# Bias term of the first attention's output projection: from 64 one-column products in block 28 to a row of 64-row products in block 27

## The edit

The bias term was 64 products of a 128 x 128 weight with a vector of one column, in block 28, six pieces in a step. It is now a row: for each half of 512 outputs and each half of 64 contraction rows, 8 products with a one-column weight (`BV`) and 512 moving columns of `WO0`; the two halves `("B", 0)` and `("B", 1)` run side by side on the two halves of the array's rows. That makes 16 pieces of two products each in block 27, two in each of steps 4 to 11, behind the bound (`GB`) of block 27. VectorE copies the row to SBUF (`BROW`, in the place of `QS`). SyncE writes it to a row of `den`, reads it back as columns into `BO2` early in block 28, and VectorE adds `BO` in block 30. The table of ternary steps (`PIECES`) stays; in block 27, 8 of its 10 steps now come before the take-out of the bias row and 2 behind it, and in block 28 no take-out stands ahead of its 8 steps.

```diff
--- before.py
+++ after.py
@@ -177,6 +177,7 @@
     WTB = [at(f"WTB{i}", 1024, BF16, R_WTB + 2048 * i) for i in range(3)]
     QS = at("QS", T, BF16, R_QS)
     KS = at("KS", T, BF16, R_QS + 4096)
+    BROW = at("BROW", 1024, F32, R_QS)
     WQP = [at(f"WQP{i}", 1024, BF16, R_WP + 2048 * i) for i in range(2)]
     WKP = [at(f"WKP{i}", 1024, BF16, R_WP + 4096 + 2048 * i) for i in range(2)]
     WV = [at(f"WV{i}", 8 * 512, BF16, R_WV + 8192 * i) for i in range(2)]
@@ -554,6 +555,7 @@
     s_s = sem("s_s")
     s_exp = sem("s_exp")
     s_pv = sem("s_pv")
+    d_bo = sem("d_bo")
     p_half = sem("p_half")
     p_turn = sem("p_turn")
     af_mm = sem("af_mm")
@@ -637,8 +639,8 @@
             row += [("V", 4 * pr + j) for j in range(4)]
         if b in (7, 23):
             row = [("T", b // 16)] + row
-        if b == 28:
-            row = [("B", 0)]
+        if b == 27:
+            row += [("B", 0), ("B", 1)]
         FILL.append(row)
     FBASE = [sum(len(r) for r in FILL[:b]) for b in range(NB + 1)]
 
@@ -650,7 +652,7 @@
         steps = sum(PIECES[b - b % 16:b])
         SLABS.append(64 * (b // 16) + min(steps, 32) + max(0, steps - 32) // 2)
 
-    TURNS = [sum(k in ("K", "Q", "V", "NK", "NQ") for k, _ in r) // 2 for r in FILL]
+    TURNS = [sum(k in ("K", "Q", "V", "NK", "NQ", "B") for k, _ in r) // 2 for r in FILL]
 
 
     BIG2 = {2: 2, 3: 3, 4: 3, 5: 4, 6: 4, 9: 3, 10: 3, 11: 2, 12: 4, 13: 4}
@@ -663,10 +665,10 @@
             plan = {2: 2, 6: 2, 9: 2, 12: 2}
         elif "V" in kinds:
             plan = {2: 2 if "T" in kinds else 1, 3: 2, 4: 3, 5: 3, 6: 4, 7: 4, 10: 4, 11: 4, 12: 4, 13: 4}
-        elif "GB" in kinds:
+        elif "B" in kinds:
+            plan = {2: 1, **{kt: 2 for kt in range(4, 12)}}
+        else:
             plan = {2: len(kinds)}
-        else:
-            plan = {kt: 6 for kt in range(2, 13)} if kinds else {}
         PLAN.append(plan)
 
     def pieces_before(b):
@@ -676,7 +678,8 @@
         share = []
         for j, (k, a) in enumerate(row):
             share.append({("K", 0): 4, ("K", 2): 3, ("Q", 0): 3, ("Q", 2): 3, ("NK", 2): 1, ("NQ", 0): 1,
-                          ("NQ", 2): 1}.get((k, a), (3, 0, 4, 0)[a % 4] if k == "V" else 0))
+                          ("NQ", 2): 1}.get((k, a), (3, 0, 4, 0)[a % 4] if k == "V" else
+                         4 if (k, a) == ("B", 0) else 0))
         share.append(2 if share and row[-1][0] == "V" else 0 if row and row[0][0] in ("K", "Q") else 1)
         upto = [PIECES[b] * sum(share[:j + 1]) // sum(share) for j in range(len(share))]
         return [n - m for n, m in zip(upto, [0] + upto)]
@@ -837,6 +840,10 @@
                 if kind == "V":
                     return e.matmul(px, x0s(c, a * 128, 128)[r:r + 64, :],
                                     WV[1][r:r + 64, c * 512:(c + 1) * 512], start=first, stop=last)
+                if kind == "B":
+                    return e.matmul(px[0:1, :], BV[r:r + 64, c:c + 1],
+                                    WO0[r:r + 64, c * 1024 + a * 512:c * 1024 + a * 512 + 512],
+                                    start=first, stop=last)
                 if kind in ("NK", "NQ"):
                     return e.matmul(px, BLK[r:r + 64, :],
                                     (KS if kind == "NK" else QS)[r:r + 64, a * 512:(a + 1) * 512],
@@ -854,7 +861,7 @@
                 for j, (kind, a) in enumerate(FILL[b]):
                     n = FBASE[b] + j
                     px = pool[:, (j % 2) * 512:(j % 2) * 512 + 512]
-                    if kind in ("K", "Q", "V", "NK", "NQ"):
+                    if kind in ("K", "Q", "V", "NK", "NQ", "B"):
 
                         if a % 2 == 1:
                             continue
@@ -865,6 +872,9 @@
                             e.wait_ge(d_wqk[nx % 2], 32 * (nx // 2 + 1))
                         if kind == "V" and a == 0:
                             e.wait_ge(d_wv[1], 16)
+                        if kind == "B":
+                            e.wait_ge(d_wo0, 16 * NFC)
+                            e.wait_ge(d_bv, 16)
                         if kind in ("NK", "NQ"):
                             e.wait_ge(n_sq, 2 * nx - (1 if kind == "NK" else 0))
                         parts = range(1) if kind in ("NK", "NQ") else range(NFC)
@@ -895,17 +905,6 @@
                         e.wait_ge(t_tot, a + 1)
                         e.matmul(px[:, 0:1], ONES_F[:, :], RS1[:, :],
                                  start=True, stop=True).then_inc(af_mm, 1)
-                    else:
-                        e.wait_ge(d_wo0, 16 * NFC)
-                        e.wait_ge(d_bv, 16)
-                        for fc in range(NFC):
-                            for c in range(NFC):
-                                m = e.matmul(px[:, fc:fc + 1],
-                                             WO0[:, c * 1024 + fc * 128: c * 1024 + fc * 128 + 128],
-                                             BV[:, c:c + 1], start=(c == 0), stop=(c == NFC - 1))
-                                if fc + c < 2 * NFC - 2:
-                                    yield
-                        m.then_inc(af_mm, 1)
                     yield
 
             scores(0)
@@ -1031,8 +1030,7 @@
                     e.tensor_scalar_mul(THRV[:, 1:2], THRV[:, 0:1], -1.0)
                     e.drain()
                 else:
-                    e.tensor_add(BO2[:, :], px[:, 0:8], BO[:, :]).then_inc(f_ev, 1)
-                    e.drain()
+                    e.tensor_copy(BROW[0:1, a * 512:(a + 1) * 512], px[0:1, :]).then_inc(f_ev, 1)
 
             for b in range(NB):
                 if b > 0:
@@ -1041,6 +1039,10 @@
                     normalize(b - 3)
                 if b > 1:
                     reciprocals(b - 2)
+                if b == 30:
+                    e.wait_ge(d_bo, 32)
+                    e.tensor_add(BO2[:, :], BO2[:, :], BO[:, :])
+                    e.drain()
                 if b < 28 and b % NT in (1, 2):
                     nx = b // NT + 1
                     dst, src = (KS, KP[nx % 2]) if b % NT == 1 else (QS, QP[nx % 2])
@@ -1147,6 +1149,14 @@
                             ).then_inc(d_rb[b % 2], 16)
 
             for b in range(NB):
+                if b == 28:
+
+                    e.wait_ge(f_ev, FBASE[28])
+                    e.dma_start(dram["den"][NB - 1:NB, :], BROW[0:1, :]).then_inc(d_bo, 16)
+                    e.wait_ge(d_bo, 16)
+                    e.dma_start(BO2[:, :], dram["den"][NB - 1].rearrange("(f p) -> p f", p=128),
+                                allow_slow_non_contiguous=True).then_inc(d_bo, 16)
+                    e.wait_ge(d_bo, 32)
                 e.wait_ge(po_ev, b + 1)
                 e.dma_start(dram["den"][b:b + 1, 0:512], TU[b % 3][64:65, 0:512]).then_inc(d_dn, 16)
                 e.dma_start(dram["den"][b:b + 1, 512:1024], TU[b % 3][0:1, 512:1024]).then_inc(d_dn, 16)
```

## The computation

```python
def _L0_attn_ref(x, Wqkv, bqkv, Wo, bo):      # H = 16 heads of 64
    qkv = x @ Wqkv.T + bqkv
    q, k, v = jnp.split(qkv.reshape(b, n, H, -1).transpose(0, 2, 1, 3), 3, axis=-1)
    attn = jax.nn.softmax(jnp.einsum('bhqd,bhkd->bhqk', q, k) / scale, axis=-1)
    out = jnp.einsum('bhqk,bhkd->bhqd', attn, v).transpose(0, 2, 1, 3).reshape(b, n, -1)
    return out @ Wo.T + bo

x = x + _L0_attn_ref(_layernorm(x), ...)          # <- here
x = x + _L0_ffn_ref(_layernorm(x), ...)           # ternary weights, GELU
x = x + _L1_attn_ref(_layernorm(x), ...)          # Taylor feature map, causal
x = x + _L1_ffn_ref(_layernorm(x), ...)           # dequantised weights, SwiGLU
```

## The kernel as it stood

| what | value |
|---|---|
| median of 3 runs | 2205.0 us (2204.48 to 2209.01) |
| profiled execution, its own time | 2207.6 us |
| its span on the slowest core | 2206.1 us |
| spans of cores 0 to 7 | 2206.1, 2192.6, 2199.8, 2186.1, 2206.0, 2191.6, 2203.4, 2180.0 us |
| mean granted TensorE clock of cores 0 to 7 | 0.983, 0.986, 0.990, 0.991, 0.982, 0.987, 0.986, 0.991 |
| TensorE busy (core 0) | 2068.5 us, 94% of the span |
| ScalarE busy | 1103.5 us, 50% |
| VectorE busy | 884.3 us, 40% |

### One profiled run, no edit

One profiled execution on the slowest core, in us unless ns is written; L12 is line 12 of the kernel. 1 busy time (PEld: TensorE's weight loads), 2 busy tenths in 40 slices (PEclk: granted clock), 3 DMA queues, 4 the chain that ended last, 5 costly groups with the idle time before them and its releaser, 6 DMA issues.

```text
span 2206.1 us, 33332 instructions; the slowest of 8 cores (2180.0 to 2206.1 us)
## 1 busy us (share of the span) xinstructions
PE 2068.5 (94%) x11464; PEld 894.2 (41%) x11464; DVE 884.3 (40%) x1194; ACT 1103.5 (50%) x1213; POOL 183.7 (8%) x296
## 2 busy tenths in 40 slices
PE   3999899889989999999999999999999999999999
PEld 1444444444433344444444443323223444444444
DVE  4555767666655640111111266634444331111111
ACT  1398898899889241222313127888893321001100
POOL 1111112221212000000000000000000000110001
PEclk8999999999989999999999999999999999999999
DMA  8346546674656655656574401212011944954437
GB/s 100 66 133 178 139 133 169 183 188 142 195 180 206 163 127 145 148 147 140 153 153 96 77 1 31 66 39 40 16 35 35 121 64 71 144 76 76 71 53 110
DMA packets 311726, 243.11 MB, mean 110 GB/s; under 512 B 207760, under 2 KB 273296, under 8 KB 311440
## 3 DMA queue, kind: packets, MB, share of 16 engines
q0 software_dynamic: 112448, 147.87, 32.2%
q1 hardware_dynamic: 199120, 93.12, 17.3%
HBM read 270.83 MB, written 25.69 MB: 134 GB/s over the span
## 4 chain that ended last, share of the span: by engine, by line
PE 77%; ACT 8%; DMA 3%; DVE 3%; issue 3%; DVEq 1%; ACTq 0%; SPq 0%; POOL 0%; POOLq 0%
PE S L1687 15%; PE G L1218 10%; PE S L1206 10%; PE G L1713 7%; PE G L820 6%; PE G L1467 6%; ACT P L945 6%; PE G L845 4%; PE S L1442 4%; PE S L796 3%; PE G L1423 2%; ACT PA L1536 2%; PE S L1174 2%; PE G L1489 1%; PE S L1311 1%
## 5 line engine op out<-in xcount | busy, mean ns | idle before, releaser
L945 ACT ACTIVATE P<-S,NEGC 128x1024 bf16<-128x1024 f32 x512 | 543.6, 1112 | 67.6 <-PE S L796 59.7
L820 PE MATMUL G<-P,V 64*128 64x512 bf16 x2040 | 392.8, 385 | 49.2 <-ACT P L945 40.4
L1536 ACT ACTIVATE PA<-S,CB 128x1024 bf16<-128x1024 f32 (+1 forms) x320 | 297.8, 987 | 56.4 <-PE S L1442 53.5
L1725 ACT ACTIVATE MASK<-S 128x512 bf16<-128x512 f32 x96 | 57.4, 598 | 365.1 <-PE S L1687 365.0
L1230 ACT ACTIVATE HID<-S,B 128x512 bf16<-128x512 f32 x128 | 86.9, 686 | 281.9 <-PE S L1206 281.6
L820 PEld LDWEIGHTS G<-P,V 64*128 64x128 bf16 x2040 | 124.6, 93 | 250.5 <-issue 222.8
L1218 PE MATMUL G<-HID,W2S 128*128 128x512 bf16 x1024 | 221.7, 379 | 4.5 <-ACT HID L1230 4.5
L1206 PE MATMUL S<-XL,W1S 128*128 128x512 bf16 x1024 | 222.5, 379 | 0.2 <-issue 0.2
L796 PE MATMUL S<-QP,KP 64*128 64x512 bf16 x1024 | 204.9, 383 | 1.1 <-PEq L537 1.1
L1687 PE MATMUL S<-XL,WGS 128*128 128x512 bf16 x768 | 182.8, 381 | 3.0 <-DMA WUS<-wu 2.8
L1467 PE MATMUL G<-PA,V 128*128 128x512 bf16 (+3 forms) x640 | 176.2, 358 | 6.8 <-DVE PA L1585 4.4
(11 more groups left out here) (183 smaller groups left out, 2023.8 us busy)
## 6 DMA issues: line engine op xcount, KB each, us to landing
WSL<-w POOLq DMA_DIRECT2D x128, 512.0 KB, 5.4
W1S<-w1b SPq DMA_DIRECT2D x32, 1024.0 KB, 5.4
W2S<-w2b SPq DMA_DIRECT2D x32, 1024.0 KB, 6.7
WGS<-wg POOLq DMA_DIRECT2D x12, 1024.0 KB, 9.0
WDS<-wd POOLq DMA_DIRECT2D x16, 768.0 KB, 8.6
WUS<-wu POOLq DMA_DIRECT2D x11, 1024.0 KB, 13.5
RB<-rden SPq DMA_DIRECT2D x64, 128.0 KB, 4.3
w1b<-WTB POOLq DMA_DIRECT2D x32, 256.0 KB, 3.6
```

Of the source, the lines that this page charges most:

```text
L820: m = e.matmul(G[b % 2][:, aa * 512:(aa + 1) * 512], V0[r:r + 64, v0:v0 + 128], P[i % 4][r:r + 64, aa * 512:(aa + 1) * 512], start=(kt == ...
L945: e.activation(P[i % 4][:, :], S[:, (i % 2) * 1024:(i % 2) * 1024 + 1024], AF.Exp, bias=NEGC[pr % 2][:, 0:1]).then_inc(s_exp, 1)
L1536: e.activation(P1[i % 4].rearrange("p (a f) -> p a f", a=2)[:, :, off:512], S[:, (i % 2) * 1024:(i % 2) * 1024 + 1024].rearrange("p (a f) ...
```

## On the chip

New time over old: 0.9964, so close to no change.

| | before | after |
|---|---|---|
| median of 14 runs each, taken together | 2209.24 us | 2201.39 us |
| ratio after to before | | 0.9964, 95% interval 0.9950 to 0.9977 |
| profiled execution, its own time | 2207.6 us | 2196.66 us |
| its span on the slowest core | 2206.1 us (core 0) | 2195.1 us (core 4) |
| mean of the eight spans | 2195.7 us | 2188.5 us |

The kernel is faster by 0.36%, about 8 us. Four of the 14 runs of either kernel were disturbed (2233 us or more, the cores of one die at a lower clock after the change); the ratio leaves them out, and the medians of the other ten are 2208.5 and 2200.1 us. After the change the cores' spans are 2188.3, 2194.4, 2180.5, 2194.1, 2195.1, 2180.0, 2191.1 and 2184.4 us.

What follows compares the result with a forecast made beforehand. ScalarE was taken to set the pace in attention blocks without fill. Core 0 loses 12 us in block 28, pays 1.5 in block 27, gains about 10; core 2 as slowest leaves 7: 2198.5 us, from 2191 to 2206.

Steps and rivals of the forecast that it cites:

- block 28 loses a wait and a half-clock stretch: Block 28, core 0: twelve exponentials take 24.49 us instead of 12.3; without products and pool wait, about 12 us go.
- block 27 pays a little: Block 27: 16 added pieces, two a step, cost 0.19 us more a step, 1.5 us for eight steps.
- The strongest way to the other side: Blocks 27 and 28: one-column weights drop TensorE's clock, steps run at about 1.9 us, time 2210 us; slower had 0.12.
- The slowest core: Kernel end: moves from core 0's 2206.1 us to core 2's 2199 or so, keeping 7 us of core 0's 10.

## Afterwards

### Why the prediction was right

The prediction was that block 28 loses a wait and a half-clock stretch, that block 27 pays a little, and that the time falls by 6.5 us to 2198.5 us. The kernel became faster by 0.36% (0.23 to 0.50%), from 2209.24 to 2201.39 us. A block is 16 steps of the first attention, here measured from its first exponential to that of the next block.

**Main cause: shown.** In block 28, near the end of the first attention, the first piece of the bias term asked for a PSUM pool that VectorE had not emptied yet. TensorE stood still for 1.2 to 3.7 us. On five of eight cores in the profiled execution its granted clock fell to half, on four of them while it still stood and on the fifth as it went on, and with the 64 products of one column in the block it stayed at half until 1.0 to 4.1 us behind the last of them. Block 28 took 25.3 us in the mean of the cores and takes 16.4 us after the change. Kernels with the wait alone (63 of the 64 products left out) and with the products alone (begun four steps later, when the pool is free) show that neither is enough:

| block 28, us, mean of eight cores | no wait | wait |
|---|---|---|
| no products | 16.4 (the change) | 19.3 |
| the 64 products | 18.1 | 25.3 (the kernel before) |

Together they cost 8.9 us, alone 1.7 and 2.9: the missing 4.3 us, a mean over the five cores whose clock fell and the three whose clock did not, go with the half clock that lasts. With the wait alone the clock came back within 7 us on each of the six cores where it fell; with wait and products it stayed at half for 20.5 to 23.9 us on each of the five, while the profile showed TensorE busy for 5.00 of 5.00 us. The Trainium skill, "TensorE: Matmul & The Clock Gate", section "What's actually happening", says that an idle stretch throttles the clock and a busy one releases it. The first half agrees with this trace, which shows the fall inside the wait; the second does not, if the profile's busy time is taken for busy, since more than 20 us of it at 0.50 did not release the clock, and here the measurement decides. Why these products keep it down stays open.

**Place or form.** The prediction named both the removed products and the removed wait, without parting them. The new form was not what counted: the old products moved to block 27 gave 0.9957 of the time before (0.9939 to 0.9974), as much as the whole change, and the row of 64-row products put back into block 28, wait and all, gave 0.9985 (0.9968 to 1.0002). Nor was the move to another block needed: the old products left in block 28, begun four steps later and with VectorE's own work put ahead of their result, gave 0.9956 (0.9934 to 0.9978). What the two kernels with the full gain share with the change is that TensorE waits for no pool and that most of VectorE's own steps come ahead of its wait for the result.

**The strongest way to the other side** was that the clock would fall in block 27 too, under the one-column weights. It did not: 1.00 on all cores in blocks 27 and 28.

**A term mis-sized.** The prediction gave the row's eight steps in block 27 0.19 us each, 1.5 us together; block 27 grew by 2.5 us (17.6 to 20.1 us). The estimate came from a stretch of projections with two pieces a step on average, 1.21 us a step, but that average mixes steps without pieces and steps with several. A projection's step with just two pieces, five pairs of products, took 1.07 us on core 0 before, from scores to scores:

```profile
570.65 0.39 PE L796 MATMUL S<-QP,KP 64*128 64x512 bf16 x2
...
571.72 0.40 PE L796 MATMUL S<-QP,KP 64*128 64x512 bf16 x2
```

There the pairs follow at 0.22 us; with the row most follow at 0.31 us, and the step takes 1.48 us with TensorE full. Eight such steps are some 3.6 us over steps of 1.02 us; block 27 grew by less, because a short stop of ScalarE (small operations for the constant that its exponentials subtract), which had made the block 1.2 us longer than one without pieces, now costs nothing: three steps across it, 630.55 to 634.97 us on core 4, take 4.42 us, no more than three others. Why the row's pairs follow more slowly was not taken apart.

**A term left out.** The prediction gave the stretch behind the attention, from the start of its last exponential to the first product of the FFN (the tail), no part. It shortened by 2.9 us in the mean, from 71.7 to 68.8 us. Before, VectorE waited for the bias term (18.28 us on core 0), did its steps on the FFN's ternary weights late, and copied the last block of the attention out of PSUM 3.2 us after the last exponential (0.8 after the change), so the output projection started later. With the old products begun late in block 28 (no wait of TensorE, clock full) this copy came 3.5 us after, the tail stayed at 71.4 us, and the gain was only 0.20% (0.07 to 0.34%); when the ternary steps were also put ahead of the wait for the bias term, the copy came 0.8 us after, the tail was 69.2 us, and the gain 0.44% (0.22 to 0.66%). The two gains alone would not settle it, since their intervals overlap; but in all five kernels whose copy came at 0.8 us the tail was 68.3 to 69.3 us, also where TensorE had waited and its clock had fallen, and in the two others 71.4 and 71.7 us. The two terms not foreseen in full, 1.0 us lost and 2.9 us won, partly cancel.

**The slowest core.** The prediction held that the end would move from core 0 (2206.1 us) to core 2, which had kept its clock and ended at 2199.8 us. That step failed in its ground: core 2 ended at 2180.5 us in the profile after, and core 4 last. Blocks 28 and 27 gave core 2 what was said, 20.0 to 16.4 and 17.6 to 20.1 us, 1.1 us together, but the stretch from the last block on differs between the cores of one execution by some 15 us (1491 to 1506 us in both profiles), and which core ends last changes from run to run. A large part of that difference is again the clock: in the profile after, core 4 stood at half clock for 23.9 us in the second layer's attention and core 2 did not (windows of core 4, then core 2):

```profile
1425.00:1448.50 23.50, 23.49 (x69) 4.52 (x68) 5.98 (x11) 15.70 (x16) 0.00 (x0) 0.50 0.12 38
...
1425.00:1448.50 23.50, 21.61 (x108) 6.76 (x108) 10.01 (x18) 20.37 (x22) 0.00 (x0) 1.00 0.09 24
```

Of the 14.6 us by which core 4 fell behind core 2 after the first attention, 7.8 us arose there, by the start times of like instructions on the two. What held is the size: less than core 0's own 9.7 us in blocks 27 and 28 came through to the slowest core. With the path to the slowest core wrong and two errors that partly cancel, it is in part luck that the forecast gain of 6.5 us came near the measured 8.

**The sum**, in the mean of the cores: -8.9 (block 28) + 2.5 (block 27) - 2.9 (tail) = -9.3 us; the mean span fell by 7.2 us and the time by 8. Of the missing 2 us, 0.9 lie ahead of block 27 and 1.1 behind the tail, where the change touches nothing; over the profiles of all seven kernels the mean start of block 27 varies from 619.8 to 622.5 us.

### What to carry to other kernels

Before filling gaps of a matmul stream with small products, look at what the first of them waits for: a wait of TensorE of 2 to 4 us made its block up to 13 us longer here, because of the clock and of what followed it. Put such work where its buffer is already free (here four steps later, or one block earlier), and put an engine's own ready work ahead of its wait for the result; the later start without that gave 0.20%, with it 0.44%. Where a stage's length falls into two groups over the cores, compare the granted clock of the groups first.

### What was not expected of the hardware

One-column products (128x128 weights, one moving column) kept the granted clock at 0.50 for 20.5 to 23.9 us between full 64-row products that in the same block, without them, let it return within 7 us; yet at a clock of 1.00 the same products left it at 1.00 on all eight cores. They are not the only work under which it stays down: core 4 after the change stood at 0.50 for 23.9 us, shown as busy for 23.49 of 23.50 us, with products of 128 to 512 moving columns. And the wait does not decide the fall by its length alone: with the products left out a core on which TensorE stood for 1.27 us fell, and two on which it stood for 2.58 and 2.45 us did not.
